# A new order for the attention stages of a fused attention and expert kernel: a third key buffer, another bank for the router, weight loads issued by ScalarE

### What does this kernel compute?

```python
def reference(x, txt, tok_W, tok_b, cls, W_qkv, W_o, router_w, w1, b1, w2, b2, gamma, beta):
    h = concat(cls, patches(x) @ tok_W + tok_b, txt)      # 16 x 165 x 256
    Q, K, V = split(layernorm(h) @ W_qkv.T)               # 16 heads of 16
    attn = softmax(causal(rope(Q) @ rope(K).T / 4))
    h = h + (attn @ V) @ W_o.T
    x2 = layernorm(h)
    top2, idx = top_k(x2 @ router_w, 2); gate = softmax(top2)
    for e in range(8):
        out = gelu(x2 @ w1[e] + b1[e]) @ w2[e] + b2[e]
        h = h + gate_e * (layernorm(x2 + out) * gamma[e] + beta[e])
    return h
```

### What was edited?

All five engines get a new order of stages in `one`, the router's part runs one round later (`b-4`), and the loop over the rounds is written out. The logits and ranks move from bank `A7` to bank `A6`. `KA` has three buffers, and the spreading of keys no longer waits for the same turned scores as that of queries. ScalarE, not the sync engine, issues the loads of expert weights. Two small steps of each norm move from GpSimd to VectorE. `rsn` now shares its memory with `qkh` and `qkl`, so its writer waits for the spreading DMAs of the sequence before. The sync engine's own list, which is not shown, is reordered likewise: the reload of `HR` comes first in the round in which it is used, and the rows of `H` are loaded two sequences ahead.

```diff
...
-        KA = sb("KA", [P, 2, PAIRS, SR], F16)
+        KA = sb("KA", [P, 3, PAIRS, SR], F16)
...
+        LG, RK = (A6[:, w:w + 2 * E].rearrange("p (a e) -> p a e", a=2) for w in (2 * E, 0))
...
         def rounds(eng, one):
-            for b in range(3):
-                one(b, b % 2)
-            with eng.Fori(0, (NB - 4) // 2) as g:
-                one(g * 2 + 3, 1)
-                one(g * 2 + 4, 0)
-            for b in range(NB - 1, NB + 3):
+            for b in range(NB + 4):
                 one(b, b % 2)
...
+            def spread_one(dst, slot, src, q):
+                for two in range(2):
+                    sp.dma_start(dst[2 * slot + two:P:8, :, 0:S], src[:, two, q, :]).then_inc(s["qk_in"], 16)
             def spread(b, par):
...
+                keys, queries = KA[:, b % 3], QA[:, par]
                 sp.wait_ge(s["hi_ok"], b + 1)
-                await_(sp, "st_ps", turned)
...
                 sp.wait_ge(s["lo_ok"], b + 1)
...
+                spread_one(keys, 1, qkl, 1)
+                await_(sp, "st_ps", 8 * (b - 1))
+                spread_one(queries, 0, qkh, 0)
+                spread_one(queries, 1, qkh, 0)
+                spread_one(queries, 2, qkl, 0)
...
             def rsqrt(mv, rs, nm, nb, which, b):
-                wait_apart(pool, s["ve" + which + "_ok"], b + 1, s["cleared"])
-                nc.gpsimd.tensor_scalar(rs[:, :, :], mv[:, :, 1:2], LN1_EPS, None, ALU.add).then_inc(s["rsp" + which], 1)
-                nc.gpsimd.tensor_scalar(nm[:, :, :], mv[:, :, 0:1], -1.0, None, ALU.mult)
-                pool.wait_ge(s["rsp" + which], 2 * b + 1)
+                pool.wait_ge(s["ve" + which + "_ok"], b + 1)
                 nc.gpsimd.tensor_tensor(rs[:, :, :], rs[:, :, :], mhalf[:, :, :], ALU.pow).then_inc(s["rsp" + which], 1)
-                pool.wait_ge(s["rsp" + which], 2 * b + 2)
+                pool.wait_ge(s["rsp" + which], b + 1)
                 nc.gpsimd.tensor_tensor(nb[:, :, :], nm[:, :, :], rs[:, :, :], ALU.mult).then_inc(s["rs" + which + "_ok"], 1)
...
             def one(b, par):
+                if there(b):
+                    rope(b)
                 if there(b - 2):
                     select(b - 2, range(2))
                 if there(b):
-                    rope(b)
-                if there(b - 2):
-                    select(b - 2, range(2, 4))
-                if there(b - 3):
-                    rsqrt(mv2, rs2, nm2, nb2, "2", b - 3)
-                if there(b):
                     lows(b)
-                if there(b - 2):
-                    select(b - 2, range(4, 6))
                 if there(b + 1) and there(b):
                     rsqrt(mv1, rs1, nm1, nb1, "1", b + 1)
                 if there(b - 2):
+                    select(b - 2, range(2, 6))
+                if there(b - 4):
+                    gates(b - 4)
+                if there(b - 2):
                     select_tail(b - 2)
+                if there(b - 4):
+                    scatter(b - 4)
                 if there(b - 3):
-                    gates(b - 3)
-                    scatter(b - 3)
+                    rsqrt(mv2, rs2, nm2, nb2, "2", b - 3)
...
             def one(b, par):
-                if there(b):
-                    x_high(b, par)
+                if there(b - 4):
+                    x2_apply(b - 4)
                 if there(b - 3):
                     o_high(b - 3)
                 if there(b - 2):
                     exps(b - 2, 0)
+                if there(b) and there(b - 1):
+                    load_w1(b)
+                    load_w2(b)
                 if there(b - 1):
                     v_copy(b - 1, 1 - par)
+                if there(b - 4):
+                    x2_turned(b - 4)
+                if there(b):
+                    highs(b)
+                if there(b - 4):
+                    x2_copy(b - 4)
                 if there(b - 2):
                     exps(b - 2, 1)
-                if there(b):
-                    highs(b)
-                if there(b - 2):
                     exps(b - 2, 2)
-                if there(b - 3):
-                    x2_apply(b - 3)
+                if there(b - 4):
+                    gate_exp(b - 4)
+                if there(b + 1) and there(b):
+                    xn_apply(b + 1)
                 if there(b - 2):
                     exps(b - 2, 3)
-                if there(b - 3):
-                    x2_turned(b - 3)
-                    x2_copy(b - 3)
-                if there(b - 1):
-                    w_high(b - 1, 1)
-                if there(b + 1) and there(b):
-                    xn_apply(b + 1)
-                if there(b - 3):
-                    gate_exp(b - 3)
                 if there(b):
                     w_high(b, 0)
-
+                if there(b + 1) and there(b):
+                    x_high(b + 1, 1 - par)
+                if there(b):
+                    w_high(b, 1)
+            load_w1(0)
+            load_w2(0)
             xn_apply(0)
+            x_high(0, 0)
...
+                link(ins)
+                nc.vector.tensor_scalar(nm[:, :, :], mv[:, :, 0:1], -1.0, None, ALU.mult)
+                return nc.vector.tensor_scalar(ve[:, :, :], mv[:, :, 1:2], LN1_EPS, None, ALU.add)
...
+                    if dst is rsn:
+                        await_(dve, "qk_in", 192 * b)
...
             def one(b, par):
-                link = Chain(dve, s["route_step"], (b - 3) * RS, s["cleared"])
-                if there(b):
-                    x_low(b, par)
+                link = Chain(dve, s["place_step"], (b - 4) * 2)
+                link2 = Chain(dve, s["route_step"], (b - 4) * RS)
+                link3 = Chain(dve, s["norm_step2"], (b - 3) * NS2)
                 if there(b - 3):
                     o_low(b - 3)
-                if there(b - 1):
-                    maxima(b - 1, 0)
                 if there(b):
                     rotate(b)
                 if there(b - 1):
+                    maxima(b - 1, 0)
+                if there(b + 1) and there(b):
+                    norm1_stats(b + 1)
+                if there(b - 1):
                     maxima(b - 1, 1)
-                if there(b - 3):
-                    residual(b - 3, link)
+                if there(b - 4):
+                    choose(b - 4, link2)
                 if there(b - 1):
                     maxima(b - 1, 2)
                     maxima(b - 1, 3)
+                if there(b - 4):
+                    place(b - 4, link)
+                if there(b - 3):
+                    residual(b - 3, link3)
+                if there(b - 1):
                     maxima_turned(b - 1, 1 - par)
                 if there(b + 1) and there(b):
-                    norm1_stats(b + 1)
-                if there(b - 3):
-                    choose(b - 3, link)
-                if there(b - 1):
-                    w_low(b - 1, 1)
+                    x_low(b + 1, 1 - par)
                 if there(b - 2):
                     o_sums(b - 2)
-                    o_norm(b - 2)
-                if there(b - 3):
-                    place(b - 3, link)
-                    assert link.n == RS, link.n
                 if there(b):
                     w_low(b, 0)
+                if there(b - 2):
+                    o_norm(b - 2)
+                if there(b):
+                    w_low(b, 1)
...
             def x_turn(b):
                 pe.wait_ge(s["xn_ok"], b + 1)
+                await_(pe, "slot_ok", b - 4)
                 await_(pe, "v_ok", 2 * (b - 1))
                 turn(A6, xn, "xT_ps")
...
             def project(b):
-                await_(pe, "slot_ok", b)
                 pe.wait_ge(s["ol_ok"], b + 1)
+                await_(pe, "x2t_ok", b)
...
             def logits(b):
                 pe.wait_ge(s["x2t_ok"], b + 1)
+                pe.wait_ge(s["v_ok"], 2 * min(b + 4, NB))
...
+                await_(pe, "slot_ok", b)
...
             def one(b, par):
                 if there(b):
-                    x_turn(b)
+                    project_qk(b, par)
                 if there(b - 1):
                     scores(b - 1, 1 - par, 0)
                 if there(b - 2):
                     scores_turned(b - 2, par, 0)
-                if there(b):
-                    project_qk(b, par)
-                if there(b - 3):
-                    project(b - 3)
+                if there(b - 1):
+                    project_v(b - 1, 1 - par, b + 1 if there(b) else b)
+                if there(b - 4):
+                    x2_turn(b - 4)
                 if there(b - 1):
                     scores(b - 1, 1 - par, 1)
-                    project_v(b - 1, 1 - par, b + 1 if there(b) else b)
                 if there(b - 2):
                     scores_turned(b - 2, par, 1)
+                if there(b - 4):
+                    logits(b - 4)
                 if there(b - 1):
                     scores(b - 1, 1 - par, 2)
                 if there(b - 2):
                     scores_turned(b - 2, par, 2)
```

(133 more changed lines are left out.)

### What did one profiled run look like?

The page is one execution under the profiler, slowest core; times in us unless marked ns, Lnnn a source line. Parts: engine busy times, 40 slices in busy tenths (PEclk is TensorE's granted clock), DMA queues, the critical chain, the costliest instruction groups (busy, mean ns, idle before and its releaser), DMA issues. The chain is left out here.

```text
span 805.4 us, 22294 instructions
## 1 busy us (share of the span) xinstructions
PE 602.0 (75%) x7096; PEld 483.1 (60%) x7097; DVE 469.5 (58%) x1207; ACT 341.8 (42%) x734; POOL 439.4 (55%) x576
## 2 busy tenths in 40 slices
PE   6335787777787877786774300999999999999991
PEld 4223565555665555564553200889989889988771
DVE  1136777667776676775662312368666667665752
ACT  1014445444344444434433100656555556555550
POOL 4024466666666676736655330056666666666663
PEclk9667877878877787876876655899999999999996
DMA  6233332333332243331321019112323322223211
GB/s 204 73 86 88 97 99 71 110 112 109 109 110 83 80 113 109 109 106 44 105 70 36 26 48 314 28 37 47 53 39 52 52 48 42 37 41 48 41 22 20
DMA packets 77133, 62.84 MB, mean 78 GB/s; under 512 B 38949, under 2 KB 72182, under 8 KB 76694
## 3 DMA queue, kind: packets, MB, share of 16 engines
q1 hardware_dynamic: 59862, 44.00, 19.6%
q0 software_dynamic: 14224, 11.95, 9.3%
q10 hardware_dynamic: 2992, 6.17, 2.3%
HBM read 36.28 MB, written 17.54 MB: 67 GB/s over the span
## 5 line engine op out<-in xcount | busy, mean ns | idle before, releaser
L1078 PE MATMUL HP<-xh,W1H 128*128 128x256 f16 (+1 forms) x464 | 119.9, 260 | 1.6 <-issue 0.8
L1079 PE MATMUL HP<-xl,W1H 128*128 128x256 f16 (+1 forms) x464 | 118.8, 258 | 0.0
L1080 PE MATMUL HP<-xh,W1L 128*128 128x256 f16 (+1 forms) x464 | 118.8, 258 | 0.0
L392 POOL DMA_INDIRECT slots<-XR,slotu x64 | 79.3, 1239 | 67.3 <-DVE slotu L660 46.7
L1093 PE MATMUL OP<-W2H,hh 128*128 x392 | 106.8, 273 | 0.2
L1095 PE MATMUL OP<-W2H,hl 128*128 x392 | 106.8, 273 | 0.0
L1094 PE MATMUL OP<-W2L,hh 128*128 x392 | 106.8, 273 | 0.0
L1137 ACT ACTIVATE hf<-HP,b1s 128x256 f32<-128x256 f32 (+1 forms) x232 | 88.3, 431 | 22.9 <-PE HP L1080 22.9
L1318 POOL TENSOR_TENSOR xb<-X,b2s 128x512 f32<-128x512 f32 (+1 forms) x29 | 30.1, 1040 | 122.4 <-DVE r L1248 97.8
L1240 DVE TENSOR_TENSOR hl<-hf,hh 128x512 f16<-128x512 f32 (+1 forms) x116 | 74.2, 648 | 28.4 <-ACT hh L1147 28.2
L1330 POOL DMA_INDIRECT out<-y,du x49 | 81.3, 1659 | 13.9 <-issue 11.6
(11 more groups left out here) (196 smaller groups left out, 1564.3 us busy)
## 6 DMA issues: line engine op xcount, KB each, us to landing
stg<-in_w SPq DMA_DIRECT2D x32, 512.0 KB, 4.9
X<-slots SPq DMA_DIRECT2D x20, 258.0 KB, 2.7
QA<-qkh SPq DMA_DIRECT2D x64, 41.2 KB
KA<-qkh SPq DMA_DIRECT2D x64, 41.2 KB
out<-HR SPq DMA_DIRECT2D x16, 128.0 KB
W2L<-in_patch_t SPq DMA_DIRECT2D x6, 288.0 KB, 8.4
H<-in_txt SPq DMA_DIRECT2D x16, 91.0 KB
HR<-in_txt SPq DMA_DIRECT2D x16, 91.0 KB
```

Source lines behind the costliest of these rows:

```text
L392: nc.gpsimd.indirect_dma_start(out=a["slots"], out_offset=bass.IndirectOffsetOnAxis(ap=slotu[0:n, half, c:c + 1], axis=0), in_=XR[0:n, hal ...
L1078: mm(out, wh, xh[:, par, k, 0:n], start=(k == 0), stop=False)
L1079: mm(out, wh, xl[:, par, k, 0:n], start=False, stop=False)
L1080: ins = mm(out, wl, xh[:, par, k, 0:n], start=False, stop=(k == KD - 1))
```

### What were the times without the change?

| | before |
|---|---|
| median of three runs (lowest to highest), us | 811.57 (810.34 to 812.33) |
| profiled execution, its own time, us | 807.35 |
| its span in the trace, us | 805.4 |
| instructions | 22294 |
| busy: TensorE, VectorE, GpSimd, ScalarE, us | 602.0, 469.5, 439.4, 341.8 |
| mean granted TensorE clock | 0.831 |

### What did the forecast say?

The prediction took the order in which engines wait for each other, no engine being full, as the attention stage's limit. From 811.6 us, 38 saved over 15 rounds and 8 added in the drain gave 782 us, range 760 to 810.

### Faster or slower?

The edit cost 3.0% of the run time.

The changed kernel takes 833.62 us (median of five runs, 831.72 to 839.32) where the kernel before took 811.57 in the same five rounds: the ratio is 1.030, with a 95% interval of 1.0255 to 1.0337. It is slower. Every ratio in this document is taken over the executions within 1.5% of a kernel's quickest, which are all of them here.

What follows compares the result with a forecast made beforehand.

Steps and rivals of the forecast that it cites:

- What bounds a round: Attention stage, 23.2 us a round: no engine is full, the limit is the order in which engines wait for each other.
- The two waits of TensorE that should go: TensorE's waits before the query and key projection, 1.6 us, and before the second norm's turning, 1.5, should go: 3.1 us a round.
- The 1.4 us of waits for exponentials: TensorE's waits for ScalarE's exponentials, 1.4 us a round, were to stay.
- The new wait of the next tile's turning for the slots: Turning the next tile waits for VectorE's placing of slots, behind the last maxima: estimated at 0.6 us a round.
- The step that failed: GpSimd's 2.8 us a round before the scatter and the norm's wait should shrink, but neither ends on TensorE.
- The way to the other side: Scatter before GpSimd's root, ScalarE opening rounds waiting for norm and landing: rounds stay 23.2 us, total 820; slower 0.17.
- The size of the gain without the loop: Attention rounds were to fall by 2.5 us, from 23.2 to 20.7 us, saving 38 us over 15 rounds.
- The drain: End of the attention stage: routing moved a round later adds one mostly empty round, estimated at 8 us.
- Loads issued by ScalarE and the written-out loop: ScalarE issuing loads and the loop over rounds written out: both put at nothing.
- GpSimd's wait for slots: GpSimd's wait before the scatter, read as 2.8 us a round; expected to shrink.

### Why was the prediction wrong?

The prediction was 782 us, from 760 to 810; measured were 833.6. The main cause of the loss is a loop through the single buffer of normed tokens, `XR`, which the new order makes longer than a round of the kernel before: norm, turning, logits, choice, slots, scatter, landing, and only then the next sequence's norm. In a round that was followed step by step it was 26.4 us long, and ScalarE waited 8.6 us a round for the landing. With the norm written into another tile, so that it no longer waits for the landing, and the copy into `XR` moved later, the kernel took 797.1 us. With GpSimd's root for the next norm taken ahead of the scatter as well it took 765.5 us, against 811.0 for the kernel before beside them; the buffer and the root's place are called the two holds of the loop below. With the root ahead of the scatter alone, the buffer still single, one run took 878.3 us: the scatter starts later and the loop grows. With the norm only later in ScalarE's list the median was 814.5 us.

Point by point:

- **What bounds a round.** The prediction said: no engine is full, the order of waiting is the limit. That was right, before and after.
- **The two waits of TensorE that should go, 3.1 us a round.** Half right. The wait before the query projection went. The wait before the turning of the second norm did not: 18.2 us in nine rounds, 2.0 each, where ten had 1.6 each. The 1.4 us of waits for exponentials were to stay and went; waits for maxima came, 19.9 us in nine rounds. The new wait of the next tile's turning for the slots, 0.6 us by an estimate with no row behind it, shows as 7.9 us in nine rounds (the profile names nothing that ended it, but in the round followed the turning began 0.1 us after the slots were done).
- **The step that failed: that GpSimd's wait before the scatter and the norm's wait for its root "neither ends on TensorE".** GpSimd's wait did shrink, from 29.6 us in ten rounds to 7.8 in nine. But both were judged by who waited for them in the middle of the kernel before, where the norm came about 5 us or more after the scatter's last issue and never met the landing between 160 and 400 us. The landing, 4.0 us in the round that was followed, left only 1 to 2 us of that, by estimate. The new order uses up more. It puts the norm first in ScalarE's list, and the output split, the rotation, the maxima and the exponentials stand behind it, so the logits end 8.1 us after the norm and not 4.8. Over all 15, rounds were to fall by 2.5 us; they rose by 1.5, from 23.2 to 24.75, which is 22.7 of the 32 us between the two traces.
- **The way to the other side.** The prediction named this mechanism, the scatter ahead of the root and ScalarE opening each round with a wait for both, but held the rounds at 23.2 us and gave it less weight than the gain. It read the wait as a delay that other work would cover. It had not added up the loop: with the lists as they now stand, 8.1 + 6.8 + 7.4 + 4.0 us is longer than a round before. A row of the kernel before would have told: in its drain, behind 400 us, ScalarE waits for the landing three times, up to 10.8 us, and the norms come 21.9 us apart. That was a warning for a round of 20.7 us.
- **The size of the gain without the loop.** A round was forecast at 20.7 us. With both holds of the loop removed the rounds took 20.9 us. That is in part luck, since the terms did not hold one by one: the waits for exponentials all but went, one of 8.1 us apart, and waits for the row of maxima came, 14.1 us in nine rounds.
- **The drain, from the last value projection to the token counts.** Forecast 8 us longer, measured 10.3 us longer. This too was luck: the reason given was the routing's extra round, but with that round kept and both holds removed the drain was 2.8 us shorter than before, 70.5 against 73.3 us. What lengthened it was the loop: with the norm written apart alone it was 75.5 us.
- **Loads issued by ScalarE and the written-out loop, put at nothing.** Not tried by themselves, nor was the third key buffer. No row of waits between 160 and 400 us names the loads of weights.
- **A reading.** GpSimd's wait for slots, 29.6 us of 240, is 2.9 us a round and not 2.8; the sum does not use it.

The Trainium skill, page "DMA: Bandwidth & Descriptors", section "Anatomy of one DMA — SWDGE (gpsimd) path", says that a DMA issued by GpSimd has a fixed cost of about 2 us, most of it for the confirmation that the last byte has landed. This case's trace has a longer time, but not of quite the same thing: from the end of the last issue to the norm that waits for it 3.4 to 5.3 us pass, 4.0 in the round followed, and the moving of the rows is part of that.

### What carries over to other kernels?

Before moving a stage to the head of an engine's list, follow each buffer that it writes once around: from the writer over all readers back to the next write, the DMA's landing included, and add up the durations, with what stands ahead of each step in its engine's list. If the sum is longer than the round that is hoped for, the buffer sets the pace. Rows of waits from the middle of a stage tell which loops are closed there now, not which a new order will close; the drain, where other work has run out, can show a loop that is nearly closed, as the kernel before did. And a fix on one part of such a loop can cost time until the other part is open: taking the root ahead of the scatter cost 45 us with the single buffer and gave 31.6 us without it.

### What did the runs show that was not expected?

The scatter's fourth issue took 1.35 us in some rounds and 2.1 to 2.2 us in others (2.23 in the round shown), where the kernel before never had one over 1.36. In the kernel after, every fourth issue of 1.5 us or more ran beside VectorE's split of `W2L`, and none at 1.35 us did; but with both holds removed two at 1.34 us (130.90 and 297.85) ran beside it too, so the cause stays open.

Rarer and longer is a gap within one scatter. At 398 us the fourth issue followed the third after a pause of 4.8 us that no row explains; all other pauses within a scatter are 0.3 us. The timeline of GpSimd, kernel after and then before:

```profile
392.27 1.35 POOL L374 DMA_INDIRECT slots<-XR,slotu  x1 [0.31 <-issue]
398.44 1.35 POOL L374 DMA_INDIRECT slots<-XR,slotu  x1 [4.82 <-issue]
```

```profile
355.65 1.35 POOL L392 DMA_INDIRECT slots<-XR,slotu  x1 [0.30 <-issue]
362.48 1.35 POOL L392 DMA_INDIRECT slots<-XR,slotu  x1 [5.47 <-ACT PT L472]
```

The kernel before has it as well, although its rounds are a loop, and so has each of the four trial kernels, from 4.7 to 7.6 us. In all six traces it is the same place: the last of the four issues of the eleventh sequence, the 44th in all. So neither the new order nor the written-out loop makes it. Its cause is not known.

TensorE's granted clock was lower in the slower kernel: 0.72 and 0.78 in two stretches of 80 us, against 0.79 in both before and 0.87 in the first of them with both holds removed. Busy time alone does not order it: with only the norm later in ScalarE's list it was 0.81 with 57.3 us of TensorE busy and 0.74 with 60.5. The value projection's matmuls take 273 ns at the higher of the two levels (2.4 GHz), where all 64 of line L719 ran before, and 421 ns at the lower (1.2 GHz).
